# A gated cross-attention and expert layer: GpSimd's work in another order, and a prologue in which the first batch's queries and keys are placed in another way

### Which function is being tuned?

```python
# attention, for each batch
q = layernorm(x) @ Wq.T;  k = ctx @ Wk.T;  v = ctx @ Wv.T      # split in 4 heads
attn = softmax(q @ k.T / 8)
x = x + tanh(g_xattn) * ((attn @ v) @ Wo.T + bo)
# expert layer on n = layernorm(x), tokens = 8 * 512
logits = ln(n, router_ln) @ router_w.T + router_b
topw, topi = top_k(softmax(logits), 2);  topw /= topw.sum()
y = sum over the two experts e: topw_e * (gelu(ln(n, expert_ln_e) @ w1_e.T + b1_e) @ w2_e.T + b2_e)
out = x + tanh(g_ffn) * y
```

### What does the change do?

In POOL's list each `xT` low half now follows one of the two `w1` scalings, `residual` comes ahead of `ctx_low`, and in batches that scatter and aren't the last, `scale_of_x` and the first four scatters stand ahead of the `zT` low halves. `prefix` goes from unit 14 to 15, with the routing operations spread over more places; the last batch keeps its old places. In the prologue `xT` comes ahead of `k`; ACT and DVE write batch 0's queries into place; the keys go by sixteen transfers, eight for each half of the heads, with the load of batch 1's `x` behind them. The scale of batches 0 and 1 is shared: DVE adds epsilon and makes the last product, POOL takes the power. Batch 1's statistics and scale, the router constants and bias move from the prologue into batch 0's first units. The filler matmuls go. (`x_stats` and the body of the router constants are as before.)

```diff
@@ -268,19 +269,22 @@
         PRE = ["xT0", "xT1", "k0", "k1", "q0", "q1", "v0", "v1"]
         POST = ["oT0", "oT1", "out0", "out1", "zT0", "zT1", "logits", "prefix"]
         UNIT_OF = {"oT0": 1, "oT1": 1.5, "xT0": 2, "out0": 2.5, "xT1": 3, "out1": 3.5, "k0": 5, "k1": 6, "q0": 7, "q1": 8,
-                   "zT0": 9.5, "zT1": 10, "v0": 11, "logits": 12, "v1": 13, "prefix": 14}
+                   "zT0": 9.5, "zT1": 10, "v0": 11, "logits": 12, "v1": 13, "prefix": 15}
         BOTH = list(UNIT_OF)
-        AT = {"ctx_high": 0, "z_norm": (7, 7, 8, 8), "gap": 14, "w1_high": (4, 5), "x_stats": (6, 7, 8, 9), "x_norm": (13, 14, 14, 15),
-              "z_stats": (3, 3, 4, 4), "o_norm": (5, 9, 13), "w1_first": (5, 6, 11, 12)}
+        AT = {"ctx_high": 0, "z_norm": (7, 7, 8, 8), "gap": 15, "w1_high": (4, 5), "x_stats": (6, 7, 8, 9), "x_norm": (13, 14, 14, 15),
+              "z_stats": (3, 3, 4, 4), "o_norm": (5, 9, 14), "w1_first": (5, 6, 11, 12)}
+        LAST_O_NORM, LAST_GAP = (5, 9, 13), 14
         LAST_W2_HIGH = {0: (2,), 2: (3,), 3: (4,), 4: (5,), 5: (6,), 6: (7,), 9: (8,), 10: (9,), 11: (10,), 14: (11, 12)}
         LAST_W2_LOW = {1: (2,), 3: (3,), 4: (4,), 5: (5,), 6: (6,), 7: (7,), 10: (8,), 11: (9,), 12: (10,), 14: (11,)}
         FIRST_W2 = {7: 0, 9: 1}
         X_AHEAD = 2
-        ROUTE = {(12, 3): (0, 1, 2, 3), (13, 0): (4, 5, 6, 7), (13, 1): (8, 9, 10, 11)}
+        ROUTE = {(12, 3): (0, 1, 2, 3), (13, 0): (4, 5), (13, 1): (6, 7), (14, 0): (8, 9), (14, 1): (10, 11)}
+        LAST_ROUTE = {(12, 3): (0, 1, 2, 3), (13, 0): (4, 5, 6, 7), (13, 1): (8, 9, 10, 11)}
+        LAST_UNIT = {"prefix": 14}
         NEEDS = {"q0": "xT1", "logits": "zT1", "out0": "oT1"}
...
@@ -313,14 +317,15 @@
-        FIRST = numbered(["k0", "k1", "xT0", "xT1", "q0", "q1", "v0", "v1"], 0, 0, 0, 0, banks=4)
+        FIRST_UNIT = {"xT0": 4, "xT1": 5, "k0": 6, "k1": 7, "q0": 8, "q1": 9, "v0": 11, "v1": 13}
+        FIRST = numbered(["xT0", "xT1", "k0", "k1", "q0", "q1", "v0", "v1"], 0, 0, 0, 0, banks=4)
...
@@ -555,25 +560,23 @@
-            def place_first_q():
-
-                q1 = [step for step in FIRST if step.name == "q1"][0]
-                sp.wait_ge(side_done, q1.k + 1)
+            def place_first_k(c):
+
+                sp.wait_ge(side_done, [step for step in FIRST if step.name == f"k{c}"][0].k + 1)
                 settle(sp)
-                for toks, placed in ((slice(0, P), q_first_placed), (slice(P, S), q_placed)):
-                    for src in (two_hi["q"], two_lo["q"]):
-                        row = 0 if src is two_hi["q"] else HD
+                for dst, rows in ((k_hl[0], (0, HD)), (k_lh[0], (HD, 0))):
+                    for row, src in zip(rows, (two_hi["k"], two_lo["k"])):
                         for i in range(2):
-                            sp.dma_start(q_st[0][row:row + HD, i:HEADS:2, toks], src[i * HD:(i + 1) * HD, :, toks]).then_inc(placed, 16)
+                            sp.dma_start(dst[row:row + HD, 2 * c + i, :], src[i * HD:(i + 1) * HD, c, :]).then_inc(k_first_placed[c], 16)
             def store_x2(b):
                 sp.wait_ge(z_stats, b + 1)
                 settle(sp)
                 sp.dma_start(acc_v[b] if isinstance(b, int) else acc_v[bass.ds(b, 1)].rearrange("a p j d -> (a p) j d"), x2).then_inc(x2_stored, 16)
+            place_first_k(0)
+            place_first_k(1)
             load_x(1)
-            place(FIRST, "k", 0)
-            place_first_q()
...
@@ -686,8 +689,8 @@
-                link(ln_step, b * X_STEPS + 1, pool.tensor_scalar(rs[:, 0, :], mv[:, 0, :, 1], LN_EPS, None, ALU.add))
-                link(ln_step, b * X_STEPS + 2, pool.tensor_tensor(rs[:, 1, :], rs[:, 0, :], half[:, :], ALU.pow))
+                link(ln_step, (b - X_AHEAD) * X_STEPS + X_AHEAD + 1, pool.tensor_scalar(rs[:, 0, :], mv[:, 0, :, 1], LN_EPS, None, ALU.add))
+                link(ln_step, (b - X_AHEAD) * X_STEPS + X_AHEAD + 2, pool.tensor_tensor(rs[:, 1, :], rs[:, 0, :], half[:, :], ALU.pow))
...
@@ -743,46 +746,50 @@
             pool.wait_ge(pads_ready, 1)
             pool.dma_start(rows_dram[E * REGION:E * REGION + TILE, :].rearrange("(s p) n -> p s n", p=P), pad_rows[:, :, :]).then_inc(rows_sent, 16)
-            scale_of_x(0)
-            scale_of_x(1)
+            for b in range(X_AHEAD):
+                pool.wait_ge(ln_eps, b + 1)
+                wait(pool, ln_done, b)
+                settle(pool)
+                pool.tensor_tensor(rs[:, 1, :], rs[:, 0, :], half[:, :], ALU.pow).then_inc(ln_step, 1)
             def batch(b, par):
-                final = b == B - 1
-                if not final:
+                final, pieces = b == B - 1, w1_pieces(b)
+                if b > 1:
+                    pool.wait_ge(rows_ready, b - 1)
+                    residual(b - 1)
+                if final:
+                    scatter(b - 2, (0,))
+                else:
                     ctx_low(b + 1)
                     if b == 0:
                         pool.wait_ge(gates_done, 1)
                         residual(0)
-                    if b > 1:
-                        residual(b - 1)
-                else:
-                    residual(b - 1)
-                    scatter(b - 2, (0,))
-                for n in w1_pieces(b)[:2]:
-                    w1_scale(n, n % 2)
+                xT, zT = ([step for step in steps_of(b) if step.kind == kind] for kind in ("xT", "zT"))
+                for n in range(2):
+                    if not final:
+                        w1_scale(pieces[n], n)
+                        turned_low(xT[n])
                 if b > 0:
                     scale_of_z(b - 1)
-                for step in steps_of(b):
-                    if step.kind == "xT":
-                        turned_low(step)
                 if final:
                     scatter(b - 2, (1,))
-                for n in w1_pieces(b)[:2]:
+                for n in pieces[:2]:
                     w1_low(n, n % 2)
                 if b == B - 2:
                     pool.wait_ge(pv_mm, b * UNITS)
                     pool.memset(v_last[:, :, :, HD:HDS], 1.0).then_inc(values_one, 1)
-                for n in w1_pieces(b)[2:]:
+                for n in pieces[2:]:
                     w1_scale(n, n % 2)
-                for step in steps_of(b):
-                    if step.kind == "zT":
-                        turned_low(step)
                 if b + X_AHEAD < B:
                     scale_of_x(b + X_AHEAD)
-                for n in w1_pieces(b)[2:]:
+                if b > 1 and not final:
+                    scatter(b - 2, (0,))
+                for step in zT:
+                    turned_low(step)
+                for n in pieces[2:]:
                     w1_low(n, n % 2)
                 if b > 1 and not final:
-                    scatter(b - 2)
+                    scatter(b - 2, (1,))
             over_batches(pool, batch)
             residual(B - 1)
...
@@ -857,8 +864,11 @@
-                    if not (isinstance(b, int) and b == 0):
-                        act.wait_ge(*((q_placed, Q_DMAS * b) if step.kind == "q" else (k_placed, K_DMAS * b)))
+                    if b == 1 and step.kind == "k":
+                        for placed in k_first_placed:
+                            act.wait_ge(placed, K_FIRST)
+                    elif b > 1:
+                        act.wait_ge(*((q_placed, Q_DMAS * (b - 1)) if step.kind == "q" else (k_placed, K_DMAS * (b - 1))))
...
@@ -934,6 +944,8 @@
+                    if first and u in (2, 3):
+                        normalise_x(1, (2 * u - 4, 2 * u - 3))
...
@@ -947,7 +959,7 @@
-                    if u == AT["gap"] and not first:
+                    if u == (LAST_GAP if final else AT["gap"]) and not first:
...
@@ -963,11 +975,13 @@
-                if step.name == "xT1":
-                    act.wait_ge(small_in, 16 * SMALL_LOADS)
-                    act.activation(gx[:, :], gx[:, :], ACT.Tanh).then_inc(gates_tanh, 1)
-                    act.activation(gf[:, :], gf[:, :], ACT.Tanh).then_inc(gates_tanh, 1)
-            normalise_x(1, range(NT_TOK))
+                if step.kind == "q":
+                    act.wait_ge(side_hi, step.hi + 1)
+                    for i in range(2):
+                        act.activation(q_st[0][0:HD, 2 * step.half + i, :], two_hi["q"][i * HD:(i + 1) * HD, step.half, :], ACT.Copy).then_inc(q_first_high, 1)
+            act.wait_ge(small_in, 16 * SMALL_LOADS)
+            act.activation(gx[:, :], gx[:, :], ACT.Tanh).then_inc(gates_tanh, 1)
+            act.activation(gf[:, :], gf[:, :], ACT.Tanh).then_inc(gates_tanh, 1)
...
@@ -1127,12 +1141,14 @@
-                if u == 0:
-                    pe.wait_ge(k_placed, K_DMAS * (b + 1))
-                    if b == 0:
-                        pe.wait_ge(q_first_placed, Q_DMAS)
-                if u == (HEADS if b == 0 else 0):
-                    pe.wait_ge(q_placed, Q_DMAS * (b + 1))
+                if b == 0 and u in (0, 2):
+                    c = u // 2
```

(128 more changed lines are left out.)

### Where does the old version spend its time?

How to read it: one execution, slowest core, us unless ns; L and a number is a source line. 1 busy time by engine, 2 the same in 40 slices (tenths; PEclk the granted TensorE clock), 3 DMA queues, 4 the chain that set the end, 5 groups by cost and what they waited for, 6 DMA issues and landing times.

```text
span 758.6 us, 22693 instructions
## 1 busy us (share of the span) xinstructions
PE 705.3 (93%) x7282; PEld 593.1 (78%) x7283; DVE 590.3 (78%) x1423; ACT 451.9 (60%) x913; POOL 359.1 (47%) x297
## 2 busy tenths in 40 slices
PE   8778989898989899979999999999899999999994
PEld 6646676766666667878889989888889888889884
DVE  5788898989898988987678787777677767777763
ACT  3769888888888888877655533433434323333421
POOL 3487546777778686545226413322223053322333
PEclk9999999999999999989999999999999999999998
DMA  8754443636372727775235523345333843323313
GB/s 216 218 117 129 130 117 97 205 89 212 86 216 65 210 71 210 216 237 162 44 50 171 97 41 58 49 105 154 100 44 52 257 60 52 50 48 42 56 18 39
DMA packets 69300, 86.98 MB, mean 115 GB/s; under 512 B 7776, under 2 KB 62304, under 8 KB 69024
## 3 DMA queue, kind: packets, MB, share of 16 engines
q1 hardware_dynamic: 55696, 67.63, 31.8%
q0 software_dynamic: 13520, 18.23, 14.5%
HBM read 44.25 MB, written 29.00 MB: 97 GB/s over the span
## 4 chain that ended last, share of the span: by engine, by line
PE 51%; DVE 16%; ACT 9%; issue 9%; POOL 7%; DMA 5%; DVEq 1%; SPq 0%; ACTq 0%; POOLq 0%
PE psum L1059 46%; DVE neg_max L1661 3%; DVE arena L1531 2%; POOL arena L741 2%; ACT arena L910 2%; DMA rows_r<-expert_rows 2%; ACT arena L928 2%; PE psum L1082 2%; PE psum L1195 1%; PE psum L1145 1%; POOL expert_rows L733 1%; DMA acc_rows<-v_y,y_idx 1%; DVE arena L1565 1%; DMA out<-v_y,y_idx 1%; DVEq L387 1%
## 5 line engine op out<-in xcount | busy, mean ns | idle before, releaser
L986 ACT ACTIVATE late<-psum,b_s 128x256 f32<-128x256 f32 (+1 forms) x320 | 125.1, 451 | 140.3 <-PE psum L1059 140.2
L1059 PE MATMUL psum<-arena,late 128*128 x1728 | 194.6, 273 | 0.7 <-issue 0.4
L1059 PE MATMUL psum<-v_z,w_hi 128*128 128x256 f16 (+1 forms) x1248 | 186.3, 262 | 4.3 <-DVE v_z L1695 4.0
L1059 PEld LDWEIGHTS psum<-arena,late 128*128 128x128 f16 x1728 | 168.8, 98 | 20.6 <-issue 1.4
L1059 PE MATMUL psum<-v_z,w_lo 128*128 128x256 f16 x496 | 135.2, 273 | 0.0
L804 POOL DMA_INDIRECT acc_rows<-v_y,y_idx x40 | 65.1, 1627 | 148.1 <-DVE v_y L1742 124.1
L1059 PEld LDWEIGHTS psum<-v_z,w_hi 128*128 x1248 | 116.1, 98 | 17.7 <-issue 6.2
L1716 DVE TENSOR_TENSOR late<-late 128x512 f16<-128x512 f32 x144 | 98.8, 693 | 8.3 <-ACT late L999 4.5
L804 POOL DMA_INDIRECT out<-v_y,y_idx x30 | 47.5, 1585 | 111.4 <-DVE v_y L1742 67.3
L910 ACT ACTIVATE arena<-psum,neg_max 128x512 f32<-128x512 f32 x128 | 88.5, 692 | 12.4 <-DVE neg_max L1661 12.4
L1661 DVE TENSOR_REDUCE neg_max<-psum 128x1 f32<-128x512 f32 x128 | 87.0, 681 | 3.9 <-PE psum L1059 2.9
(11 more groups left out here) (242 smaller groups left out, 1179.8 us busy)
## 6 DMA issues: line engine op xcount, KB each, us to landing
arena<-arena SPq DMA_DIRECT2D x92, 128.0 KB, 2.4
rows_r<-expert_rows SPq DMA_DIRECT2D x32, 260.0 KB
stage<-in_w1T SPq DMA_DIRECT2D x16, 512.0 KB, 6.1
arena<-in_x SPq DMA_DIRECT2D x8, 512.0 KB, 4.2
late<-in_x SPq DMA_DIRECT2D x8, 512.0 KB, 4.9
late<-in_w2T SPq DMA_DIRECT2D x8, 512.0 KB, 5.5
acc_rows<-late SPq DMA_DIRECT2D x8, 512.0 KB, 3.2
stage<-in_w2T SPq DMA_DIRECT2D x8, 512.0 KB, 6.3
```

The lines of the kernel that those rows point to most:

```text
L986: last = act.activation(hid[:, m, cols], bank_h[m][:, cols], ACT.Gelu, bias=b1_s[:, bass.ds(e * HC + 2 * m + i, 1)], scale=1.0 / W_SCALE)
L1059: last = pe.matmul(dst, a, b_, start=start and i == 0, stop=stop and i == len(pairs) - 1)
```

### How long did it take before?

| | |
|---|---|
| time, median of 3 runs | 759.29 us (759.21 to 760.83) |
| the profiled execution: its time, its span | 760.34 us, 758.6 us |
| PE busy | 705.3 us (93%) |
| DVE busy | 590.3 us (78%) |
| ACT busy | 451.9 us (60%) |
| POOL busy | 359.1 us (47%) |

### What was predicted before the run?

It took the attention batches as bound by TensorE's instruction order, VectorE and ScalarE almost as full, POOL slack but inside the loop. 759.3 + 30 + 1.4 - 9 - 4 + 0 = 777.7, say 777 us, range 764 to 788.

### Did it help?

The kernel now needs 5.7% more time.

The kernel after takes 802.22 us (median; 799.81 to 806.15), the kernel before 759.25 us beside it: a ratio of 1.0567, 95% interval 1.0513 to 1.062. I had forecast 777 us, in 764 to 788. The profiled execution of after has a span of 804.1 us, 45.5 more than before's 758.6, at a mean granted clock of 0.95.

A forecast was written before the change was run, and what follows sets the result against it.

The forecast's parts named there:

- A new TensorE stall of 7.4 us in four batches: At logits in batches 2 to 5, TensorE waits for zT low halves behind POOL's scale of x and four scatters: +30 us.
- The 1.4 us for batch 1: At batch 1's logits, only the scale of x stands ahead of the zT low halves: about +1.4 us.
- After each stall VectorE and ScalarE have caught up: In the units after each of four stalls, TensorE runs closer to its own speed: -1 us each, -4 together.
- The new prologue, net 0: Before and in batch 0: earlier first scores against batch 1's work moved into VectorE's units 0 and 1; -3 to +3 us.
- the forecast 3: In the prologue, the first scores, which waited until 25.92 us, start 3 us earlier without eight query transfers.
- TensorE's waits for the `xT` low half and for the routing chain removed: In the attention batches, waits for xT (4.9 us) and for routing before prefix (4.6 us) go: -9 us.
- The way to the other side: At logits, the zT low halves don't hold TensorE; removed waits and the prologue's 3 us leave 748 us; faster: chance 0.14.

### Why the direction was right and the size wrong

The main cause of the loss is the place of the `zT` low halves in POOL's list. Behind the scale of x and four scatters they finish so late that TensorE stands idle in front of the router logits for 7.6 us in batch 2 and 7.2 us in each of batches 3 to 5. With those two lines alone put back the kernel took 760.45 us instead of 802.22; with them alone moved in the kernel before, it took 803.85 us against 760.89. The forecast was slower, at 777 us; the time is 25 us above that.

- A new TensorE stall of 7.4 us in four batches, +30. Right, from rows of before alone. The trace shows waits of 7.6 and three times 7.2 us. By a mark that every batch has, a stalled batch took 45.0 us with TensorE kept busy during the stall and 37.8 us with the low halves first, 7.2 us less: 28.8 us for four. The 1.4 us for batch 1, which has only the scale of x in front, came out as 1.6 (39.33 us against 37.74).
- After each stall VectorE and ScalarE have caught up and TensorE runs closer to its own speed: -1 each, -4. This is the step that failed, sign included. There is next to no catching up: with the clock held at 1.00 by fillers, a batch with 7.26 us of fillers and waiting took 7.1 us longer. And the forecast had no term for the clock. After the stall the granted clock is 0.50 for at least 4 us (1.2 instead of 2.4 GHz), and a pair of score matmuls takes 1.06 us instead of 0.60. With 115 filler matmuls in each stall the clock stayed at 1.00 there and the kernel took 790.63 us instead of 802.22: the clock costs 11.6 us by the medians, 10.6 by the four stalled batches (2.7 each, 47.7 us against 45.0). With the 4 us forecast the other way that is about 15 us of the 25. By the Trainium skill, "TensorE: Matmul & The Clock Gate", section "What's actually happening", the throttled state is the default one and activity releases it; the runs agree: 0.50 behind the idle stretch, 1.00 behind the filled one.
- The new prologue, net 0, between -3 and +3. Wrong: with the new prologue alone the kernel took 767.82 us against 760.89, a loss of 6.9 us. The first scores did start 4.8 us earlier (21.16 us), more than the forecast 3. But the maximum for unit 3, at 30.41 us before, started at 34.89: in VectorE's list there stood in front of it batch 1's statistics (from 29.50, when x was there), 1.25 us of waiting for GpSimd's power, and a scale product that took 2.07 us. I had named this work and its late load, and priced it against the gain without adding up the chain.
- TensorE's waits for the `xT` low half and for the routing chain removed, -9. Close in size, and in half of it by luck. The rest of POOL's order and the later `prefix` save 7.4 us (767.82 with the new prologue alone, 760.45 with these and the low halves first). The wait for `xT` (4.9 us) is gone, as forecast. The wait for the routing chain (4.6 us) isn't: the kernel after has 4.5 us in the same six batches. Another wait, which the forecast didn't name, went in its place: TensorE's for the low halves of the probabilities that VectorE makes, 9.0 us with the new prologue alone and 2.1 with the rest added.
- The way to the other side, "it ends faster, at 748": the low halves do hold TensorE, so it didn't come about. Its own terms give 759.3 - 9 - 3 = 747.3.

The terms as measured, from before's 759.3: 28.8 + 1.6 of stall, 10.6 of clock, 6.9 of prologue, -7.4 of order give 799.8, against 802.2 measured; 2.4 us are in none of them. How the prologue's 6.9 us divide stays open. With the low halves first, neither batch 1's x loaded first (760.26 us) nor the clock held up by fillers in batch 0 (760.93 us) moved the time from 760.45, although their traces had batch 1 earlier, by 1.1 and 0.6 us. Moving batch 1's statistics back ahead of the loop wasn't tried.

### What carries over to other kernels?

Price a reordering of a slack engine by what waits for each result and not by the engine's load: POOL was under half busy over the run, and eight microseconds of work whose results weren't yet needed, put in front of two operations of 1.15 us that TensorE needed, cost 42 us over four batches. A stall of TensorE has two prices: its length (7.2 us here) and the slower clock behind it (2.7 us more), and the other engines' catching up gave back some 0.15 us of it. When first work starts earlier, follow each engine's list of instructions a few units on: 4.8 us won at the first scores were 4.5 us lost three units later.

### What did the runs show that I had not expected?

- The clock cost. Idle for 7.6 us, TensorE ran at 0.50 for the next 4 us and was back at full speed some 6 us after the stall. In before the clock is 1.00 from 20 to 336 us; behind its longest wait, 2.5 us in front of `prefix` in the last batch (to 335.41 us), it is 0.62 in 336 to 342 us.
- A short wait costs the clock in one execution and not in another. In batch 1 TensorE waits 1.5 us at `logits`, both in the kernel after and in that with fillers in the four later stalls, and in the 8 us ahead both had run at 1.00. Behind the wait the clock stayed at 1.00 in the first and fell to 0.61 in the second, whose batch 1 took 40.96 us instead of 39.33 by the mark. The stretch behind the wait in each (length, busy time of each engine, granted clock, DMA share, GB/s):

```profile
105.00:109.00 4.00, 3.66 (x67) 3.30 (x68) 2.65 (x11) 1.15 (x3) 0.20 (x1) 1.00 0.98 319
```
```profile
104.00:108.00 4.00, 3.73 (x46) 2.96 (x47) 1.56 (x7) 0.80 (x2) 0.12 (x1) 0.61 0.97 327
```

- A VectorE product of 128 x 4 elements took 2.07 us at 32.90 and ended at 34.97, within 0.02 us of the end of a GpSimd operation that had begun at 32.83 (2.12 us); alone, in the prologue, the same line took 0.165 us. With batch 1's x loaded first both stood 0.86 us earlier and kept their lengths. The Trainium skill, "SBUF — State Buffer", section "Who interferes with whom", has an exclusive lock on the port pair that the two engines share; the two ends agree with it. How much of the 6.9 us it makes was not measured.
- A small gain early in the run didn't show at the end. With batch 1's x loaded first, 1.1 us won by a mark in batch 1 (92.32 us against 93.43) was still there at the seventh batch's mark (318.15 against 319.21) and gone at the last one (366.87 against 365.80). In between, the granted clock was lower for longer: 0.59, 0.50 and 0.88 in the three stretches of 5 us from 335 us on, against 0.66, 0.69 and 0.96 in those from 331 us on. A gain of 1 us is also within the interval of the two medians.
